# VectorE's order and two fold copies in the first block, and a three-part product in the tail

### What is the reference?

```python
x = x + latent_attention(layernorm(x))      # 16 heads, rope, causal; ctx @ W_o + b_o
x = x + cross_attention(layernorm(x), ctx)  # 16 heads over 1500 context rows, layer norm of delta
x = x + feed_forward(layernorm(x))

def _qdot(x, w, out_dtype=BF16):
    return jnp.dot(x.astype(E4M3), w.astype(E4M3), preferred_element_type=out_dtype)
ff_gate = _qdot(x, w_gating[0])
gate_value = jax.nn.gelu(ff_gate)
ff1 = _qdot(x, w_gating[1])
activations = gate_value * ff1
outputs = _qdot(activations, w_linear)
```

### What was edited?

In the first block VectorE turns both query tiles ahead of the maximum of the scores, and copies two of the four products of the value and output weights (ScalarE copied all four). At the ninth step TensorE does the context key product ahead of the scores. In the second block the doubling of the weights comes in step 12, where it was in step 19, and GpSimd makes a third set, the weights times -2, in step 15. The activation's product has three parts (`T8`, `H8`, `C8`) in place of two; the subtraction that made `D8`, three filling matmuls, and the widening copy ahead of the turn of the quantized rows are gone. That turn is a matmul of the 8-bit rows with the identity.

```diff
@@ first block, TensorE
-                        pe.wait_ge(vo_read, i - 1)
+                        pe.wait_ge(vo_taken, i - 1)
...
+                    if k == HEAD_STEPS:
+                        pe.wait_ge(tile_read, place(HEAD_STEPS - 1, 3))
+                        context.key_product(nc, pe, unit_after(k), bank[0])
                     if known(u):
                         scores(u)
...
-                    if unit_after(k) is not None:
-                        if k == HEAD_STEPS:
-                            pe.wait_ge(tile_read, place(HEAD_STEPS - 1, 3))
+                    if unit_after(k) is not None and k > HEAD_STEPS:
                         context.key_product(nc, pe, unit_after(k), bank[0])
@@ first block, ScalarE
-                        for i in range(QUADS):
+                        for i in range(QUADS // 2, QUADS):
                             keep_value_output(i)
@@ first block, VectorE
+                def take_value_output(i):
+                    if i == 0:
+                        dve.wait_ge(rope_low[1], 2)
+                    dve.wait_ge(vo_done, i + 1)
+                    nc.vector.tensor_copy(WVO[:, 2 * i:2 * i + 2, :], bank[Z_BANK + i % 2][:, 0:2 * H].rearrange("p (a n) -> p a n", a=2)).then_inc(vo_taken, 1)
...
-                    if known(u):
-                        maximum(u)
                     if project:
                         turned_by(COS, k, 0, Q[:, 2 * k, :], BQ2)
-                    if known(u):
-                        full_maximum(u)
-                    if project:
...
                         turned_by(SIN, k, 1, QR[k % 2][:, :], BQS)
                     if known(u):
+                        maximum(u)
+                        full_maximum(u)
                         exp_offset(u)
...
                     if project:
+                        if k == 4:
+                            take_value_output(0)
                         turned_by(COS, k, 2, K[:, k, :], BKR)
+                        if k == 4:
+                            take_value_output(1)
                         turned_by(SIN, k, 3, KR[k % 2][:, :], BKS)
@@ second block, GpSimd
-                    if n == 3 * STEPS + 1:
+                    if n == 2 * STEPS:
                         pool.wait_ge(w_ready, LINEAR_PIECES)
                         nc.gpsimd.tensor_scalar(WL8x2[:, :], WL8[:, :], 2.0, None, ALU.mult).then_inc(wx2_ready, 1)
+                    if n == 2 * STEPS + 3:
+                        nc.gpsimd.tensor_scalar(WL8n[:, :], WL8[:, :], -2.0, None, ALU.mult).then_inc(wx2_ready, 1)
@@ tail, TensorE
-                    pe.wait_ge(delta_step[g], WIDEN + 1)
-                        mm = nc.tensor.transpose(dst[:, kt * T:(kt + 1) * T], XQ[:, kt * P:(kt + 1) * P], IDB[0:T, 0:T])
+                    pe.wait_ge(delta_step[g], QUANT + 1)
+                        mm = nc.tensor.matmul(bank[D_BANK][:, kt * T:(kt + 1) * T], X8[:, kt * P:(kt + 1) * P], IDB[0:T, 0:T], start=True, stop=True)
...
-                        for rest, ready, part, weights in ((0, t_ready, T8, WL8), (1, rest_ready, D8, WL8x2)):
-                            if g and half and rest:
-                                stay_busy(3, K_BANK if g == 0 else FF_BANKS[1][0][0])
+                        for step, ready, part, weights in ((0, t_ready, T8, WL8), (1, half_ready, H8, WL8x2), (2, clamped, C8, WL8n)):
@@ tail, VectorE
-                    nc.vector.tensor_scalar(C8[:, e % 2, :], H8[:, e % 2, :], FP8_MAX / 2, -FP8_MAX / 2, ALU.min, ALU.max).then_inc(clamped, 1)
-                    dve.wait_ge(clamped, e + 1)
-                    nc.vector.tensor_tensor(D8[:, e, :], H8[:, e % 2, :], C8[:, e % 2, :], ALU.subtract).then_inc(rest_ready, 1)
+                    nc.vector.tensor_scalar(C8[:, e, :], H8[:, e, :], FP8_MAX / 2, -FP8_MAX / 2, ALU.min, ALU.max, saturate=False).then_inc(clamped, 1)
```

More of the change, by code:

```diff
@@ L389, in latent_attention @@
         small_done, small_read = sem("small_done"), sem("small_read")
-        weights_high, bvb_ready, vo_done, vo_read, ob4_done, ob4_ready, ob_done, ob_ready = (
-            sem(s) for s in ("weights_high", "bvb_ready", "vo_done", "vo_read", "ob4_done", "ob4_ready", "ob_done", "ob_ready"))
+        weights_high, bvb_ready, vo_done, vo_taken, vo_read, ob4_done, ob4_ready, ob_done, ob_ready = (
+            sem(s) for s in ("weights_high", "bvb_ready", "vo_done", "vo_taken", "vo_read", "ob4_done", "ob4_ready", "ob_done", "ob_ready"))
         tile_done, tile_read = sem("tile_done"), sem("tile_read")
@@ L655, in values @@
                     else:
-                        pe.wait_ge(vo_read, QUADS)
+                        pe.wait_ge(vo_read, QUADS // 2)
                     for half in range(2):
@@ L839, in keep_value_output @@
                 def keep_value_output(i):
-                    if i == 0:
+                    if i == QUADS // 2:
                         act.wait_ge(rope_low[1], 2)
@@ L1143, in cross_and_feed_forward @@
         WG8 = sb("WG8", [P, 2 * KT * F], BF16)
-        WL8, WL8x2 = (sb(n, [P, FT * H], BF16) for n in ("WL8", "WL8x2"))
+        WL8, WL8x2, WL8n = (sb(n, [P, FT * H], BF16) for n in ("WL8", "WL8x2", "WL8n"))
         RAW = sb("RAW", [P, 2, WCH])
@@ L1153, in cross_and_feed_forward @@
         X8 = sb("X8", [T, H], FP8)
-        XQ = sb("XQ", [T, H], BF16)
         XB = sb("XB", [P, KT, T], BF16)
@@ L1159, in cross_and_feed_forward @@
         spent = RAW[:, :, :].rearrange("p i n -> p (i n)")
-        C8 = spent[:, 0:FW].bitcast(BF16).rearrange("p (a n) -> p a n", a=2)
-        D8 = sb("D8", [P, 2 * PAIRS, FW], BF16)
-        H8 = spent[:, 2 * FW:2 * FW + FW // 2].bitcast(FP8).rearrange("p (a n) -> p a n", a=2)
+        C8, H8 = (spent[:, i * FW:(i + 1) * FW].bitcast(FP8).rearrange("p (a n) -> p a n", a=4) for i in range(2))
         T8 = sb("T8", [P, 2 * PAIRS, FW], FP8)
@@ L1167, in cross_and_feed_forward @@
         last_up_ready = sem("last_up_ready")
-        t_ready, clamped, rest_ready, wx2_ready, y_done, y_ready, r_ready, last_y_ready, last_r_ready, stored = (
-            sem(s) for s in ("t_ready", "clamped", "rest_ready", "wx2_ready", "y_done", "y_ready", "r_ready", "last_y_ready", "last_r_ready", "stored"))
+        t_ready, clamped, wx2_ready, y_done, y_ready, r_ready, last_y_ready, last_r_ready, stored = (
+            sem(s) for s in ("t_ready", "clamped", "wx2_ready", "y_done", "y_ready", "r_ready", "last_y_ready", "last_r_ready", "stored"))
         FF_BANKS = (((V_BANK, K_BANK), (V_BANK, K_BANK)), ((0, 2), (1, 3)))
@@ L1173, in cross_and_feed_forward @@
         DELTA_BANKS = (D_BANK, 0)
-        READ, STATS, AGGR, CENTER, JOIN, STATS3, AGGR3, QUANT, WIDEN = range(9)
+        READ, STATS, AGGR, CENTER, JOIN, STATS3, AGGR3, QUANT = range(8)
         def spread(engine, b, part):
@@ L1389, in turn_quantized @@
                 def turn_quantized(g):
-                    pe.wait_ge(delta_step[g], WIDEN + 1)
-                    dst = bank[D_BANK][:, 0:KT * T // 2].bitcast(BF16)
+                    pe.wait_ge(delta_step[g], QUANT + 1)
                     for kt in range(KT):
-                        mm = nc.tensor.transpose(dst[:, kt * T:(kt + 1) * T], XQ[:, kt * P:(kt + 1) * P], IDB[0:T, 0:T])
+                        mm = nc.tensor.matmul(bank[D_BANK][:, kt * T:(kt + 1) * T], X8[:, kt * P:(kt + 1) * P], IDB[0:T, 0:T], start=True, stop=True)
                     mm.then_inc(ff_turned, 1)
@@ L1422, in output @@
                         pe.wait_ge(w_ready, LINEAR_PIECES)
-                        pe.wait_ge(wx2_ready, 1)
+                        pe.wait_ge(wx2_ready, 2)
                     pe.wait_ge(gate_ready, 2)
@@ L1433, in output @@
                                 mm = nc.tensor.matmul(bank[Y_BANKS[g]][0:T, 0:H], ff_tile(part[:, 2 * g:2 * g + 2, :], m), weights[:, m * H:(m + 1) * H],
-                                                      start=(m == 0 and not rest), stop=(m == FT - 1 and rest == 1))
+                                                      start=(m == 0 and step == 0), stop=(m == FT - 1 and step == 2))
                     mm.then_inc(y_done, 1)
@@ L1520, in keep_quantized @@
                         act.wait_ge(up_done, 2)
-                    src = bank[D_BANK][:, 0:KT * T // 2].bitcast(BF16)
-                    nc.scalar.activation(XB[:, :, :], src.rearrange("p (k t) -> p k t", k=KT), ACT.Copy).then_inc(xb_ready, 1)
+                    nc.scalar.activation(XB[:, :, :], bank[D_BANK][:, 0:KT * T].rearrange("p (k t) -> p k t", k=KT), ACT.Copy).then_inc(xb_ready, 1)
                 def keep_gate(e):
@@ L1540, in half_product @@
                     act.wait_ge(prod_ready, e + 1)
[L1541 to L1546, removed]
+                    act.wait_ge(w_top, ALL_PIECES)
+                    nc.scalar.activation(H8[:, e, :], PR_[:, e % 2, :], ACT.Copy, scale=0.5, saturate=False).then_inc(half_ready, 1)
                 def keep_first_output():
@@ L1704, in delta @@
                         dve.wait_ge(rstds[g], 2)
```

(10 more changed lines are left out.)

### Where does the old version spend its time?

The page is one execution under the profiler, slowest core; times in us unless marked ns, Lnnn a source line. Parts: engine busy times, 40 slices in busy tenths (PEclk is TensorE's granted clock), DMA queues, the critical chain, the costliest instruction groups (busy, mean ns, idle before and its releaser), DMA issues.

```text
span 240.8 us, 7767 instructions; the slowest of 8 cores (239.5 to 240.8 us)
## 1 busy us (share of the span) xinstructions
PE 225.2 (94%) x3358; PEld 186.5 (77%) x3358; DVE 153.4 (64%) x291; ACT 134.7 (56%) x261; POOL 94.7 (39%) x102
## 2 busy tenths in 40 slices
PE   7898989899799988899999999999999999999973
PEld 2686986677578767798899988998889888885461
DVE  2158766146554435848496598856865989655784
ACT  2265525643445504766685756666647665679171
POOL 1115564276553432942522687245543093000001
PEclk9999999999999999999999999999999999999998
DMA  5999495101302026621233040405000000000001
GB/s 118 272 234 219 127 264 193 67 9 41 85 4 64 21 85 203 192 86 39 72 106 89 3 171 4 166 12 175 3 3 3 3 3 0 7 5 4 0 0 38
DMA packets 12277, 19.19 MB, mean 80 GB/s; under 512 B 1239, under 2 KB 10068, under 8 KB 12244
## 3 DMA queue, kind: packets, MB, share of 16 engines
q1 hardware_dynamic: 12244, 18.71, 27.5%
HBM read 18.48 MB, written 0.23 MB: 78 GB/s over the span
## 4 chain that ended last, share of the span: by engine, by line
PE 48%; DVE 7%; ACT 5%; issue 2%; DVEq 0%; ACTq 0%
PE banks L1336 12%; PE banks L156 11%; PE banks L169 10%; PE banks L1358 8%; ACT xa_PB L1514 2%; DVE xa_X L1705 2%; PE banks L1386 2%; PE banks L1374 1%; DVE xa_PB L1640 1%; PE banks L1415 1%; PE banks L1315 1%; PE banks L1440 1%; DVE xa_V L191 1%; ACT L1592 1%; ACT xa_RAW L1546 0%
## 5 line engine op out<-in xcount | busy, mean ns | idle before, releaser
L1514 ACT ACTIVATE xa_PB<-banks,xa_BIA,xa_SCL 125x896 f32<-125x896 f32 x48 | 50.1, 1096 | 32.1 <-PE banks L1336 31.6
L134 POOL TENSOR_TENSOR all_CW<-all_CTX,all_CH 128x500 fp32r<-128x500 f32 x24 | 31.9, 1329 | 55.4 <-ACT all_CH L129 55.2
L1640 DVE TENSOR_SCALAR xa_PB<-xa_PB 125x1792 f32<-125x1792 f32 (+1 forms) x25 | 28.4, 1135 | 28.1 <-ACT xa_PB L1514 28.0
L169 PE MATMUL banks<-all_WVhigh,all_CH 128*125 128x256 f32 x96 | 28.1, 292 | 0.0
L169 PE MATMUL banks<-all_WVlow,all_CH 128*125 128x256 f32 x96 | 27.0, 281 | 0.0
L169 PE MATMUL banks<-all_WVhigh,all_CW 128*125 128x256 f32 x96 | 26.9, 280 | 0.0
L822 ACT ACTIVATE la_PE<-banks,la_NM 112x112 f32<-112x112 f32 x32 | 10.9, 352 | 19.8 <-DVE la_NM L933 19.8
L156 PE MATMUL banks<-all_CH,all_WKhigh 128*128 128x500 f32 x48 | 21.1, 440 | 0.5 <-PEq L466 0.5
L169 PEld LDWEIGHTS banks<-all_WVhigh,all_CH 128*125 128x125 f32 x96 | 17.8, 185 | 2.2 <-issue 1.3
L156 PE MATMUL banks<-all_CW,all_WKhigh 128*128 128x500 f32 x48 | 18.6, 388 | 0.0
L156 PE MATMUL banks<-all_CH,all_WKlow 128*128 128x500 f32 x48 | 18.6, 387 | 0.0
(11 more groups left out here) (240 smaller groups left out, 605.0 us busy)
## 6 DMA issues: line engine op xcount, KB each, us to landing
all_CTX<-in_ctxT SPq DMA_DIRECT2D x12, 500.0 KB, 4.1
xa_RAW<-in_w_gating SPq DMA_DIRECT2D x4, 512.0 KB, 5.5
la_QUT<-in_W_quT SPq DMA_DIRECT2D x4, 384.0 KB, 10.9
la_QUT<-in_W_o SPq DMA_DIRECT2D x3, 512.0 KB, 6.2
xa_RAW<-in_w_linear SPq DMA_DIRECT2D x2, 512.0 KB, 6.0
la_KUA<-in_ku SPq DMA_DIRECT2D x1, 520.0 KB, 7.3
la_WVO<-in_W_qr SPq DMA_DIRECT2D x2, 256.0 KB, 9.2
la_WVO<-in_W_qr SPq DMA_DIRECT2D x4, 128.0 KB, 10.8
```

The costliest lines, as they stand in the source:

```text
L134: nc.gpsimd.tensor_tensor(self.CW[:, j % 2, kt, :], self.CTX[:, j % 2, kt, :], self.CH[:, j % 2, kt, :], ALU.subtract).then_inc(self.low, 1)
L169: mm = nc.tensor.matmul(v_bank[0:TK, i * H:(i + 1) * H], parts[a][:, j % 2, kt, tokens], self.WV[c][:, kt, :], start=(kt == 0 and a == c), ...
L1514: nc.scalar.activation(PB[:, n % PB_RING, i, :, :], banks[0:TK, 2 * i:2 * i + KT, 0:QW], ACT.Exp, scale=SCL[:, at:at + 1], bias=BIA[:, at: ...
L1640: nc.vector.tensor_scalar(e, e, E_HI, E_LO, ALU.min, ALU.max).then_inc(clipped, 1)
```

### How long did it take before?

| what | value |
|---|---|
| time, median of 3 runs | 245.87 us (242.9 to 272.09) |
| the profiled execution's own time | 242.66 us |
| its span, slowest core | 240.8 us (the cores: 239.5 to 240.8) |
| TensorE busy | 225.2 us (94%) |
| VectorE busy | 153.4 us (64%) |
| ScalarE busy | 134.7 us (56%) |
| GpSimd busy | 94.7 us (39%) |
| granted TensorE clock, mean | 0.997 |

### Faster or slower?

The edit cost 3.1% of the run time.

The changed kernel took 251.23 us (median of 4 runs, 251.1 to 251.57), the kernel before 242.9, 243.09 and 245.87 us (a fourth execution, of 272 us, fell in a slower state of the chip, and such executions are left out of every time and ratio of this document); the ratio is 1.031, with a 95% interval of 1.027 to 1.034. The forecast was 242.0 us, range 237.8 to 246.0, so the time lies above the range.

The account below looks back on a forecast made before the run. The prediction took TensorE to bound the span: 242.7 - 2.5 (first block) - 1.1 (tail) + 3.4 (middle) = 242.5 us. Weighing the case in which the holds miss (239), it said 242.0 us, range 237.8 to 246.0.

Parts of the forecast that it names:

- TensorE bounds the span: Whole span: TensorE is busy for 94% of it and from 91 to 218 us waits for almost nothing.
- only waits of TensorE count: Whole span: a change pays only where TensorE waits now, and costs where it makes TensorE wait.
- VectorE's instructions are held until the GpSimd instruction ends: Second block: a clip at 169.8 us and a weight-piece clamp at 187.02 would be held, the clamp for 4 to 5 us.
- the holds cost 3.4 us net: Middle: about 3 us of waiting at one hold, 0.8 at the other, less the 0.4 of today: 3.4 us lost.
- The first hold: Thirteenth step, about 168 to 174 us: GpSimd's instruction would hold a clip, costing TensorE 0.8 us.
- The second: About 186 to 192 us: a held clamp passes the 1.5 us slack of the keys, about 3 us of waiting.
- the old wait of 0.4 us: Kernel before: GpSimd's doubling stretched VectorE's quantization from 0.41 to 4.14 us, costing TensorE about 0.4 us.
- the first block gains 2.5 us: First block: waits of 0.80 us (weight copy), 1.37 (exponentials) and 0.6 (query turn) counted as 2.5 us gained.
- the tail gains 1.1 us: Tail: the 1.04 us subtraction goes and one more group of four matmuls is hidden, gaining 1.1 us.
- removing the widening copy brings nothing: Tail: the 0.29 us copy's removal gains nothing, because ScalarE is loading a table until 230.2 us.
- The strongest way to the other side: Slower case: both holds in full, 6 us, TensorE's clock lost for a while, first block's gain halved: about 247.5 us.

### Why was the prediction wrong?

The main cause of the measured 3%: two GpSimd instructions of 6.2 us each, the doubling of the feed-forward weights in step 12 and their product by -2 in step 15, hold VectorE's clip (5.38 us in place of 1.09) and its clamp of a weight piece (5.67 in place of 0.69), and TensorE waits 1.4, 1.6 and 3.6 us for what comes late behind them. Put alone into the kernel before, which takes about 243 us, they took it to 252.36 us; cut into eight pieces each, in the changed kernel, they left it at 242.43 us, against 251.23.

- That TensorE bounds the span, and that only waits of TensorE count: right. The loss of the middle is the sum of its new waits and of the time at the lower clock within 0.1 us, and the tail is set by the number of its matmuls.
- That VectorE's instructions are held until the GpSimd instruction ends: right, and the instructions were the ones named. The clip ended 0.94 us behind the GpSimd instruction and the clamp 0.55 us behind. This is what the Trainium skill has in SBUF — State Buffer, section Who interferes with whom: GpSimd and a VectorE instruction of a two-port mode use one pair of ports, and the later one is blocked for the whole of the other's instruction; a VectorE instruction with two inputs in SBUF contends with a GpSimd instruction that reads there. The trace agrees for the clip and the clamp, and for the two-input product of four elements a row that took 1.20 us in place of 0.16. For VectorE's two-input instruction on bfloat16 the hold was shorter: with both products put off to step 19 it took 3.04 us in place of 1.22, but ended 0.65 us before the GpSimd instruction did, on all eight cores.
- That the holds cost 3.4 us net: this is the step that failed, a term of the sum that was sized at less than half. The first hold was put at 0.8 us; it cost 1.4 us at the key product and, as I had not followed VectorE's backlog to the end of the step, 1.6 us more at the projection of the attention output, which waited for a product that VectorE did only at 181.71 us. The second was put at about 3 us; it cost 3.6 us and then 1.5 us more, as the granted clock was 0.50 from 202 to 205 us. Net of the old wait of 0.4 us, the middle lost 7.8 us on the slowest core of the profiled run, and up to 8.8 on the two cores where the low clock lasted longer.
- That the first block gains 2.5 us: the waits that were to go, went (0.8 us for the weight copy, 1.37 for the exponentials, 0.68 for a query turn), but the block became only 0.65 us shorter. Waits of 1.1, 0.8, 0.4, 0.3 and 0.25 us came up. The trace shows where the two largest come from, though no run tried it alone: with VectorE's query turns first, two GpSimd instructions of 1.28 us came forward onto VectorE's small ones for the softmax offset, one of which then took 1.20 us in place of 0.16, and further on two more of these took 1.14 and 0.86. I had added up the waits that end and had not asked what the earlier work would collide with.
- That the tail gains 1.1 us: wrong. The subtraction is gone as forecast, but the third group of matmuls isn't hidden. In the old kernel TensorE had paused only 0.39 us for the subtraction, and had three filling matmuls ahead of that. With 48 output matmuls in place of 32 it has work without a gap from the gates to the end, 5.40 us for the output matmuls as before, and the last clamp is ready 1.2 us before TensorE reaches its group. With eight of them left out the tail was 0.9 us shorter. I counted the four matmuls that follow the last clamp, not the twelve that were added ahead of them.
- That removing the widening copy brings nothing because of ScalarE's table load: this agrees with the trace, where the turn ends at 238.61 us and ScalarE's copy of it begins at 239.09 us, when the table load has ended (239.08); it was not tried by itself.
- The strongest way to the other side was the one that came about, both holds in full and the clock besides; its 247.5 us was too low by 3.7 us, and the range ended below it.

Sum of what was measured on the traces: -0.65 + 7.8 (to 8.8) + 0.0, against -2.5 + 3.4 - 1.1 as forecast. From 243 us this gives 250.2 to 251.2, and 251.23 was measured.

### What carries over to other kernels?

A GpSimd instruction is priced not by its own length, but by which VectorE instruction of a held kind starts under it and what stands behind that in VectorE's order; where it can't be put behind all that TensorE needs next, cut it into pieces. Eight pieces kept GpSimd busy 60% longer here (9.76 us against 6.22), most of the difference waiting for VectorE in its turn, and took 8.8 us off the kernel. When a chain at the end is shortened by giving TensorE more matmuls, count all of them against the stretch, not only those behind the last wait.

### What was not expected of the hardware?

- Even VectorE instructions of four elements a row are held: 0.16 us became 1.20 and 1.14 us, and each ended within 0.02 us of a GpSimd instruction of 1.28 us.
- The clip of step 18 was not held by a GpSimd instruction shown as begun 0.1 us before it, when it stood right behind another held instruction (1.07 us). GpSimd's spans are rough in this profile, and why the clip came first is left open.
- The hold works both ways. A GpSimd product over 2048 columns took 6.2 us, and a piece of 256 columns 0.84 us where nothing stood against it, so cutting costs little in itself; but the pieces took 1.22 us on average, and the first 1.70 us, while a two-input VectorE instruction was running.
- The granted clock fell to 0.50 within or behind the one wait of 3.6 us, on each of the eight cores of the changed kernel (0.84 to 0.92 on average from 190 to 212 us); with the two products in pieces, and in the kernel before, it was 1.00 there on every core. The idle stretch of 1.4 us at 62 us in the kernel before left it at 1.00.
